# The last token group at the end of two attention stages, done in halves on VectorE and ScalarE

## The edit

In both attention stages the last group alone is treated in another way. ScalarE normalises its tiles 0 and 1, VectorE its tiles 2 and 3. TensorE transposes tiles 2 and 3 into one bank and then tiles 0 and 1 into the other, instead of one bank for each half of the width. VectorE copies the first of these banks to `turned`, ScalarE the second, each in one instruction; the logits are multiplied in the order of tiles 2, 3, 0, 1. In the banded stage VectorE also computes the last group's mean and reciprocal root, and its two rows, before it keeps the logits of the group before, and no longer behind them. Two semaphores are added in each stage. The banded stage's part of the diff, to which the linear stage's is the same but for names, bank numbers and the order of `keep_logits`, which stays:

```diff
                 def row_out(g):
-                    sp.wait_ge(s_rows1, GT * g + GT)
+                    if g == G - 1:
+                        sp.wait_ge(s_rows1, GT * g + GT // 2)
+                        sp.wait_ge(s_last_rows, GT // 2)
+                    else:
+                        sp.wait_ge(s_rows1, GT * g + GT)
...
-                    for t in range(GT):
+                    for t in range(GT // 2 if g == G - 1 else GT):
                         act.activation(rows1[:, g % 2, t, :], x_sb[:, g * GT + t, :], ACT.Identity,
...
+                    if g == G - 1:
+                        act.wait_ge(s_tt, g + 2)
+                        act.activation(turned[:, :, 0:GN // 2], bank[2][:, :].rearrange("p (c n) -> p c n", c=KC),
+                                       ACT.Copy).then_inc(s_tx, 1)
+                        return
                     for k in range(KC):
                         act.activation(turned[:, k, :], bank[2 + k][:, :], ACT.Copy).then_inc(s_tx, 1)
...
+                def last_normalise():
+
+                    g = G - 1
+                    dve.wait_ge(s_sh, g + 1)
+                    dve.wait_ge(s_rout[g % 2], 16 * (g // 2))
+                    dve.wait_ge(s_tt, g - 1)
+                    for t in range(GT // 2, GT):
+                        dve.tensor_scalar(rows1[:, g % 2, t, :], x_sb[:, g * GT + t, :], mean[:, 2 * GT + t:2 * GT + t + 1], rs[:, 2 * GT + t:2 * GT + t + 1],
+                                          ALU.subtract, ALU.mult).then_inc(s_last_rows, 1)
+
+                def last_turned():
+
+                    dve.wait_ge(s_tt, G)
+                    dve.wait_ge(s_lg, G - 1)
+                    dve.tensor_copy(turned[:, :, GN // 2:GN], bank[3][:, :].rearrange("p (c n) -> p c n", c=KC)).then_inc(s_last_tx, 1)
...
-                    if g >= 4:
+                    if 4 <= g < G + 2:
                         keep_logits(g - 4)
...
+                    if g == G + 2:
+                        last_normalise()
+                        keep_logits(g - 4)
...
+                last_turned()
                 keep_logits(G - 1)
...
+                def turn_last():
+
+                    g = G - 1
+                    pe.wait_ge(s_tx, KC * g)
+                    for h, ready, n in ((1, s_last_rows, GT // 2), (0, s_rows1, GT * g + GT // 2)):
+                        pe.wait_ge(ready, n)
+                        for c in range(KC):
+                            for u in range(GT // 2):
+                                at = c * GN // 2 + u * P
+                                mm = pe.transpose(bank[2 + h][:, at:at + P], rows1[:, g % 2, h * GT // 2 + u, c * P:(c + 1) * P], ident)
+                        mm.then_inc(s_tt, 1)
...
-                    pe.wait_ge(s_tx, KC * (g + 1))
+                    if g < G - 1:
+                        pe.wait_ge(s_tx, KC * (g + 1))
...
-                    for t in range(GT):
+                    for t in range(GT) if g < G - 1 else (2, 3, 0, 1):
+                        if g == G - 1:
+                            pe.wait_ge(*((s_tx, KC * g + 1) if t < GT // 2 else (s_last_tx, 1)))
                         for k in range(KC):
                             mm = pe.matmul(bank[6][:, D + t * EXPERTS:D + (t + 1) * EXPERTS],
```

More of the change, by code:

```diff
@@ L308, in attention @@
             s_lg, s_lgs = sem("a_logits_psum"), sem("a_logits")
+            s_last_rows, s_last_tx = sem("a_last_rows1_by_vector"), sem("a_last_rows1_t_by_vector")
             block = c.enter_context(nc.Block())
@@ L697, in values @@
                               start=False, stop=True).then_inc(s_o, 1)
+                def turn_last():
[8 more added lines that the diff above has]
+                        mm.then_inc(s_tt, 1)
                 def turn_1(g):
+                    if g == G - 1:
+                        turn_last()
+                        return
                     pe.wait_ge(s_rows1, GT * (g + 1))
@@ L1218, in linear_attention @@
             s_lg, s_lgs = sem("b_logits_psum"), sem("b_logits")
+            s_last_rows, s_last_tx = sem("b_last_rows1_by_vector"), sem("b_last_rows1_t_by_vector")
             block = c.enter_context(nc.Block())
@@ L1234, in row_out @@
                 def row_out(g):
-                    sp.wait_ge(s_rows1, GT * g + GT)
+                    if g == GROUPS - 1:
+                        sp.wait_ge(s_rows1, GT * g + GT // 2)
+                        sp.wait_ge(s_last_rows, GT // 2)
+                    else:
+                        sp.wait_ge(s_rows1, GT * g + GT)
                     sp.dma_start(tiled(table, g, ROW)[:, :, 0:D], rows1[:, g % 2, :, :]).then_inc(s_rout[g % 2], 16)
@@ L1308, in normalise_1 @@
                         act.wait_ge(s_tt, g - 1)
-                    for t in range(GT):
+                    for t in range(GT // 2 if g == GROUPS - 1 else GT):
                         act.activation(rows1[:, g % 2, t, :], x_sb[:, g * GT + t, :], ACT.Identity,
@@ L1317, in take_turned @@
                         act.wait_ge(s_lg, g)
+                    if g == GROUPS - 1:
+                        act.wait_ge(s_tt, g + 2)
+                        act.activation(turned[:, :, 0:GN // 2], bank[4][:, :].rearrange("p (c n) -> p c n", c=KC),
+                                       ACT.Copy).then_inc(s_tx, 1)
+                        return
                     for k in range(KC):
@@ L1461, in divide, with last_normalise, last_turned @@
                                           rden[:, t, :, :].unsqueeze(3).to_broadcast([P, KC, HG, DK]), ALU.mult).then_inc(s_os, 1)
+                def last_normalise():
+                    g = GROUPS - 1
+                    dve.wait_ge(s_sh1, g + 1)
+                    dve.wait_ge(s_rout[g % 2], 16 * (g // 2))
+                    dve.wait_ge(s_tt, g - 1)
+                    for t in range(GT // 2, GT):
+                        dve.tensor_scalar(rows1[:, g % 2, t, :], x_sb[:, g * GT + t, :], mean_var1[:, g % 2, t, 0:1], rsq1[:, g % 2, t:t + 1],
+                                          ALU.subtract, ALU.mult).then_inc(s_last_rows, 1)
+                def last_turned():
+                    dve.wait_ge(s_tt, GROUPS)
+                    dve.wait_ge(s_lg, GROUPS - 1)
+                    dve.tensor_copy(turned[:, :, GN // 2:GN], bank[5][:, :].rearrange("p (c n) -> p c n", c=KC)).then_inc(s_last_tx, 1)
                 def keep_logits(g):
@@ L1499, in _ @@
                         shift_of(g - 3)
+                    if g == GROUPS + 2:
+                        last_normalise()
                     if 2 <= g < GROUPS + 2:
                         residual(g - 2)
+                last_turned()
                 keep_logits(GROUPS - 1)
@@ L1599, in mix, with turn_last @@
                         mm.then_inc(s_y, 1)
+                def turn_last():
+                    g = GROUPS - 1
+                    pe.wait_ge(s_tx, KC * g)
+                    for h, ready, n in ((1, s_last_rows, GT // 2), (0, s_rows1, GT * g + GT // 2)):
+                        pe.wait_ge(ready, n)
+                        for c in range(KC):
+                            for u in range(GT // 2):
+                                at = c * GN // 2 + u * P
+                                mm = pe.transpose(bank[4 + h][:, at:at + P], rows1[:, g % 2, h * GT // 2 + u, c * P:(c + 1) * P], ident)
+                        mm.then_inc(s_tt, 1)
                 def turn_1(g):
+                    if g == GROUPS - 1:
+                        turn_last()
+                        return
                     pe.wait_ge(s_rows1, GT * (g + 1))
@@ L1608, in logits @@
                 def logits(g):
-                    pe.wait_ge(s_tx, KC * (g + 1))
+                    if g < GROUPS - 1:
+                        pe.wait_ge(s_tx, KC * (g + 1))
                     pe.wait_ge(s_os, GT * min(g + 4, GROUPS))
@@ L1612, in logits @@
                         pe.wait_ge(s_lgs, g)
-                    for t in range(GT):
+                    for t in range(GT) if g < GROUPS - 1 else (2, 3, 0, 1):
+                        if g == GROUPS - 1:
+                            pe.wait_ge(*((s_tx, KC * g + 1) if t < GT // 2 else (s_last_tx, 1)))
                         at = KC * NW + t * EXPERTS
```

## The program it belongs to

```python
x = x + attn_a(layernorm(x))      # banded, no softmax, then a layer norm of its output
x = x + ffn(layernorm(x))         # 8 experts, the two best by x @ Wg + bg
x = x + attn_b(layernorm(x))      # linear attention, 16 heads, output projection
x = x + ffn(layernorm(x))         # the same experts again

def ffn(x):
    logits = x @ Wg + bg
    vals, idx = top_k(softmax(logits / 5.0), 2)
    gates = normalised(vals)
    return sum over the two experts of gate * (gelu(x @ W1[e] + b1[e]) @ W2[e] + b2[e])
```

## The kernel as it stood

| what | value |
|---|---|
| median of 3 runs | 995.35 us (994.76 to 1000.57) |
| the profiled execution's own time | 997.17 us |
| its span in the profile | 995.4 us |
| mean granted TensorE clock | 0.919 of full speed |
| busy share of the span | TensorE 86%, VectorE 59%, ScalarE 44%, GpSimd 52% |
| last logits of the banded stage kept | 204.6 us from the start of the span |
| last logits of the linear stage kept | 694.8 us from the start of the span |

### Its profile

One profiled execution on the slowest core, in us unless ns is written; L12 is line 12 of the kernel. 1 busy time (PEld: TensorE's weight loads), 2 busy tenths in 40 slices (PEclk: granted clock), 3 DMA queues, 4 the chain that ended last, 5 costly groups with the idle time before them and its releaser, 6 DMA issues. The chain is left out here.

```text
span 995.4 us, 19968 instructions
## 1 busy us (share of the span) xinstructions
PE 852.8 (86%) x5560; PEld 764.5 (77%) x5560; DVE 591.5 (59%) x1551; ACT 441.2 (44%) x881; POOL 517.5 (52%) x352
## 2 busy tenths in 40 slices
PE   4899997436999999999538998998379999999993
PEld 4798987425999999999427877997269999999992
DVE  7887664574555555555335564873945555555551
ACT  2435553233555555555213332344335555555551
POOL 2456655004777777877412330110057877777873
PEclk9999998558999999999859999998579999999997
DMA  9644456472444454444342004333824444444443
GB/s 306 225 170 148 170 167 219 152 302 62 71 72 76 79 83 68 76 78 79 45 143 84 1 1 162 114 127 106 301 62 71 82 76 78 80 72 73 80 66 37
DMA packets 80771, 111.12 MB, mean 112 GB/s; under 512 B 15200, under 2 KB 67040, under 8 KB 80160
## 3 DMA queue, kind: packets, MB, share of 16 engines
q0 software_dynamic: 27264, 37.82, 23.4%
q1 hardware_dynamic: 42528, 69.93, 20.2%
q10 hardware_dynamic: 10880, 2.11, 1.2%
HBM read 62.62 MB, written 47.22 MB: 110 GB/s over the span
## 5 line engine op out<-in xcount | busy, mean ns | idle before, releaser
L995 POOL DMA_INDIRECT m_xg<-row_table,m_idx x142 | 161.0, 1134 | 148.7 <-issue 75.5
L1103 DVE TENSOR_TENSOR m_ht_lo<-m_ht,m_ht_hi 128x512 fp32r<-128x512 f32 x142 | 98.4, 693 | 147.6 <-ACT m_ht L1053 147.6
L1052 ACT ACTIVATE m_ht_hi<-bank 128x512 fp32r<-128x512 f32 x142 | 85.1, 599 | 207.1 <-PE bank L1154 205.5
L1002 POOL DMA_INDIRECT out_x<-m_y_sc,m_idx x71 | 115.2, 1623 | 43.0 <-SPq L1025 22.8
L1002 POOL DMA_INDIRECT sum<-m_y_sc,m_idx x71 | 115.4, 1625 | 42.2 <-SPq L1025 19.7
L247 PE MATMUL bank<-w_hi,m_ht_hi 128*128 x568 | 101.9, 301 | 1.5 <-ACT m_ht_hi L1052 1.5
L247 PE MATMUL bank<-w_hi,m_xt_hi 128*128 x284 | 102.2, 441 | 1.1 <-ACT m_xt_hi L1039 1.1
L1087 DVE TENSOR_TENSOR m_h<-bank,m_b 128x512 f32<-128x512 f32 x142 | 97.1, 684 | 5.5 <-PE bank L252 5.5
L1097 DVE TENSOR_TENSOR m_y<-bank,m_b 128x256 f32<-128x256 f32 x142 | 60.3, 425 | 58.3 <-PE bank L252 57.8
L252 PE MATMUL bank<-w_hi,m_ht_lo 128*128 x568 | 90.5, 281 | 0.0
L252 PE MATMUL bank<-w_hi,m_xt_lo 128*128 x284 | 90.2, 399 | 0.0
(11 more groups left out here) (197 smaller groups left out, 1642.2 us busy)
## 6 DMA issues: line engine op xcount, KB each, us to landing
a_stage<-in_w SPq DMA_DIRECT2D x16, 512.0 KB, 4.1
w_low<-a_stage SPq DMA_DIRECT2D x16, 512.0 KB, 2.9
m_w_lo<-w_low SPq DMA_DIRECT2D x4, 2048.0 KB, 15.2
w_lo<-w_low SPq DMA_DIRECT2D x2, 2560.0 KB, 10.0
a_x_sb<-in_x SPq DMA_DIRECT2D x8, 512.0 KB, 9.5
sum<-a_x_sb SPq DMA_DIRECT2D x8, 512.0 KB, 2.9
row_table<-a_rows_sb SPq DMA_DIRECT2D x8, 512.0 KB, 3.7
m_b<-in_b SPq DMA_DIRECT2D x2, 2048.0 KB, 7.3
```

The source lines that it names most:

```text
L995: pool.indirect_dma_start(xg[s % RING][:, :], None, table, bass.IndirectOffsetOnAxis(idx[:, s:s + 1], 0)).then_inc(s_g[s % RING], 16)
L1002: pool.indirect_dma_start(total, bass.IndirectOffsetOnAxis(idx[:, s:s + 1], 0), y_sc[s % RING][:, :], None, compute_op=ALU.add).then_inc(s ...
L1052: act.activation(ht_hi[:, :, :], in_bank, ACT.Gelu).then_inc(f_ghi, 1)
L1103: dve.tensor_tensor(ht_lo[:, :, :], ht[:, :, :], ht_hi[:, :, :].bitcast(F32), ALU.subtract).then_inc(f_glo, 1)
```

## Forecast, written ahead of the run

The prediction took the banded stage's end to be one serial chain of engines waiting for each other, with the experts waiting for both stages' logits. Gains of 6.6 + 1.2 + 0.4 = 8.2 us turn 995.35 into 987.2 us, range 984.0 to 990.5.

## On the chip

The edit saved 0.83% of the run time.

| | before | after |
|---|---|---|
| median of 12 runs each | 996.72 us | 988.75 us |
| lowest to highest | 990.95 to 1000.91 | 983.94 to 992.43 |
| span of the profiled execution | 995.4 us | 988.4 us |

The ratio is 0.9917, with a 95% interval of 0.9899 to 0.9934: 8.3 us less (6.6 to 10.1, of 996.72); the two medians themselves lie 8.0 us apart. The change makes the kernel faster by a little under 1%.

The account below looks back on a forecast made before the run.

Parts of the forecast that it names:

- The banded stage, forecast 6.6 us: Banded stage's end: moments run beside TensorE's other logits, then transposes and logits almost without gap, ending about 197.8, 6.6 us sooner.
- The gain arrives one for one: Both expert stages wait for the attention stages' last logits, so both ends' gains should reach the kernel's end: 8.2 us.
- The loss that was feared: Expert stages: another load phase or longer gathering waits, 0.1 us in each of 142 slot tiles, 14 us, ending about 1001.
- The linear stage, forecast 1.2 us: Linear stage's end: transposes still start at 687.82; only the 1.17 us wait for copies goes, ending 693.37 instead of 694.54.
- The faster pace for the last logits: Last logits: without idle gaps TensorE may partly regain the faster pace (1.99 against 3.58 us); 0.4 us in all, at most 3.

## Looking back

### Why the prediction was right in its total, and where two of its steps failed

The forecast was 987.2 us, 8.2 less than the 995.35 before; measured were 988.75 us and 8.3 us less (0.9917, 0.9899 to 0.9934).

**The main cause.** At the end of the banded attention stage, VectorE held the last group's statistics ready but stood 4.42 us at the semaphore of the other group's logits, because keeping these came first in its instruction order. Everything up to the experts hung on the moments behind that wait. Measured from the shift of the group before to the last logits kept, that end took 21.33 us. With only the order changed it became 4.40 us shorter (16.93 us), and the whole kernel ran at 0.9945 of the time before. With the old order kept and only the rows and copies of the last group split between VectorE and ScalarE it became 2.44 us shorter, with both 6.86. At this end the order is the larger part, the split the smaller, and the two add up. The totals do not show this ranking: 5.5 us less for the order and 5.8 for the split in both stages (3.7 to 7.9), whose ends give only 2.9; where the split's other 2.9 us came from was not found. The Trainium skill, page "PSUM — Partial Sum Buffer", section "Engine vs sequencer instructions", states that the queues of ScalarE and VectorE are strictly first in, first out; the trace agrees: the moments had their data from 187.74 us and began at 192.27, behind the instruction that waited.

**The banded stage, forecast 6.6 us, measured 6.86: right.** The step was that, once the moments run beside TensorE's other logits, TensorE goes from these to transposes and last logits almost without a gap. In the changed kernel two rows on each engine took VectorE 0.73 and ScalarE 1.09 us and were ready as TensorE came free; transposes (1.94 us) and logits (3.55 us) then ran back to back, and both copies were hidden.

**The gain arrives one for one: right.** With 16.3 us of dependent small operations put in at this place the time rose by 16.7 us (from 0.9917 to 1.0085), give or take some 3 by the intervals. With the banded stage changed alone the kernel took 6.4 us less (4.2 to 8.5), for an end that became 6.86 us shorter. The loss that was feared, of some 14 us through another phase of the experts, did not come: across seven profiles the two expert stages took 298.8 to 302.6 and 288.2 to 292.8 us. Their scatter of 4 to 5 us leaves room for a loss of a microsecond or two, which the runs neither show nor rule out.

**The linear stage, forecast 1.2 us, measured 0.43: the first step that failed.** The forecast held that the other group's sixteen logit products, 1.99 us before, would stay as they were and that the transposes would start right behind them, at a place that the halves cannot move. In the changed kernel that place came later. The granted clock fell from 2.4 to 1.2 GHz about 0.8 us after those products began, where before it fell as they ended, and they took 2.87 us. Without these 0.88 us the end would have gained an estimated 1.31, so the closing of the gaps was sized about right. It was not this profile alone: in all four kernels in which VectorE shares the linear stage's rows the products took 2.63 to 2.87 us, in the three in which it doesn't 1.95 to 2.06, with one profile of each. Why the clock falls sooner was not tried and stays open; TensorE's own work ahead of it was the same (the last transposes of the group before, then 1.17 us of waiting for ScalarE).

**The faster pace for the last logits, forecast 0.4 us, did not come: the second step that failed.** The forecast allowed 0.4 us in all for TensorE returning to full clock once the gaps were gone. In the changed banded stage it worked from 190.55 to 199.51 us with hardly a pause, at a granted clock of 0.5 throughout, and the sixteen last products took 3.55 us as before (3.58); in the linear stage the last ones took 3.55 us too. The Trainium skill, page "TensorE: Matmul & The Clock Gate", section "What's actually happening", has a busy array come back to 2.4 GHz; this trace does not show it, and the measurement decides.

That the total came within 0.1 us of the forecast 8.2 is luck. A slightly larger gain in the banded stage stood beside two smaller ones, so the ends give 6.86 + 0.43 = 7.3 us. This lies inside the interval of the measured 8.3 (6.6 to 10.1); the 1.0 us between them was not traced to any place.

### What to carry to other kernels

At the end of a stage, look on every engine for an instruction that waits for another engine while later instructions of the same engine already have their data: moving it back added no work here, and shortened the end by more (4.40 us) than splitting rows and copies between two engines (2.44). Size such a gain from the trace of the end itself, measured from a row that the change leaves alone; here the ends repeated to about 0.2 us where the stages behind them scattered by 4 to 5. Price TensorE's work at a stage's end at the clock granted there, and do not count on its coming back: here it did not, over 9 us of work without a gap.

### What the runs showed of the hardware that was not expected

- TensorE's clock did not rise over 9 us of unbroken logit products and transposes at the banded stage's end. The window of the changed kernel (start and end, length, busy time and count of TensorE, its weight loads, VectorE, ScalarE and GpSimd, the granted clock, share and rate of the DMA) has TensorE busy for 8.93 of 8.95 us at half the clock:

```profile
190.55:199.50 8.95, 8.93 (x40) 8.47 (x40) 3.74 (x17) 1.69 (x3) 0.00 (x0) 0.50 0.27 90
```

- At the linear stage's end the clock fell about 1 us sooner in all four profiles in which VectorE shares the rows: 0.8 to 1.1 us after the start of the other group's products, where in the other three it fell after 1.7 to 2.1. What links the two is not known.
- Behind the linear stage's last logits VectorE's first operation for the experts starts only 1.7 us later (691.01 to 692.71 us in the changed kernel, a wait that the row puts down to TensorE's queue), behind the banded stage's after 0.4 us. The change left both as they were (1.68 and 0.36 us before).
